# Row sums and a bias moved between TensorE and VectorE, with a new order of the steps

**Trace summary.** How to read it: one execution, slowest core, us unless ns; L and a number is a source line. 1 busy time by engine, 2 the same in 40 slices (tenths; PEclk the granted TensorE clock), 3 DMA queues, 4 the chain that set the end, 5 groups by cost and what they waited for, 6 DMA issues and landing times.

```text
span 171.9 us, 3419 instructions; the slowest of 8 cores (171.1 to 171.9 us)
## 1 busy us (share of the span) xinstructions
PE 165.3 (96%) x1207; PEld 151.4 (88%) x1207; DVE 124.5 (72%) x399; ACT 100.4 (58%) x209; POOL 74.5 (43%) x75
## 2 busy tenths in 40 slices
PE   7999999999999999999999999999999998899991
PEld 7999899789999999988979899988998798788781
DVE  0267599998762892652828964857899899999993
ACT  2055596899268556346865524393551695835482
POOL 0259560319406056071002261618593635657732
PEclk9999999999999999999999999999999999999999
DMA  5899902000001000000000000000000000000024
GB/s 139 227 301 314 307 26 67 0 0 2 0 4 61 0 4 0 0 2 4 0 0 4 0 0 0 6 0 0 2 6 0 0 0 0 4 0 2 0 102 146
DMA packets 4769, 7.42 MB, mean 43 GB/s; under 512 B 656, under 2 KB 2448, under 8 KB 4752
## 3 DMA queue, kind: packets, MB, share of 16 engines
q1 hardware_dynamic: 4320, 6.85, 12.8%
q10 hardware_dynamic: 432, 0.35, 0.9%
HBM read 6.15 MB, written 1.05 MB: 42 GB/s over the span
## 4 chain that ended last, share of the span: by engine, by line
PE 71%; DVE 11%; issue 6%; POOL 6%; ACT 3%; POOLq 1%; DVEq 0%
PE banks L215 13%; PE banks L216 13%; PE banks L217 13%; PE banks L329 8%; PE banks L221 8%; PE banks L554 3%; DVE stats L853 3%; PE banks L376 2%; PE banks L305 2%; PE banks L543 2%; POOL work L1281 2%; POOL work L1292 1%; POOL rstd L1238 1%; DVE mv L859 1%; PE banks L357 1%
## 5 line engine op out<-in xcount | busy, mean ns | idle before, releaser
L221 PE MATMUL banks<-work 128*128 128x128 f32 x192 | 25.6, 279 | 1.5 <-DVE work L1011 1.2
L221 PEld LDWEIGHTS banks<-work 128*128 128x128 f32 x192 | 23.5, 191 | 3.6 <-DVE work L1011 2.4
L1238 POOL TENSOR_TENSOR rstd<-ve,minus_half 128x4 f32<-128x4 f32 x15 | 17.1, 1140 | 20.9 <-DVE ve L863 20.6
L1011 DVE SCALAR_TENSOR_TENSOR work<-banks,row_inv,work 128x128 f32<-128x128 f32 x48 | 13.5, 342 | 3.5 <-PE banks L221 3.0
L329 PE MATMUL banks<-w,work 128*128 128x128 f32 x128 | 15.9, 276 | 0.0
L329 PEld LDWEIGHTS banks<-w,work 128*128 128x128 f32 x128 | 15.3, 192 | 0.6 <-issue 0.2
L226 ACT ACTIVATE halves<-banks 128x512 fp32r<-128x512 f32 x16 | 9.4, 595 | 10.8 <-PE banks L221 10.7
L215 PE MATMUL banks<-halves,wt_hi 128*128 128x512 f32 x36 | 14.9, 415 | 0.2 <-ACT work L688 0.2
L217 PE MATMUL banks<-halves,wt_lo 128*128 128x512 f32 x36 | 14.1, 393 | 0.0
L216 PE MATMUL banks<-halves,wt_hi 128*128 128x512 f32 x36 | 14.1, 392 | 0.0
L608 ACT ACTIVATE work<-work,cols_ident 128x512 f32<-128x512 f32 x16 | 10.7, 715 | 5.6 <-DVE work L842 5.6
(11 more groups left out here) (203 smaller groups left out, 485.6 us busy)
## 6 DMA issues: line engine op xcount, KB each, us to landing
work<-in_at SPq DMA_DIRECT2D x4, 256.0 KB, 6.5
ad<-in_ad SPq DMA_DIRECT2D x4, 256.0 KB, 5.8
work<-in_x SPq DMA_DIRECT2D x3, 256.0 KB, 7.4
out<-work SPq DMA_DIRECT2D x3, 256.0 KB, 2.6
factor_points<-in_even_taps SPq DMA_DIRECT2D x1, 576.0 KB, 8.4
work<-in_odd_taps SPq DMA_DIRECT2D x1, 512.0 KB, 10.3
work<-in_products_ih SPq DMA_DIRECT2D x1, 384.0 KB, 8.3
w<-in_w SPq DMA_DIRECT2D x1, 256.0 KB, 8.5
```

The source lines that it names most:

```text
L221: last = pe.matmul(psum[:, g, :], lhs(g), rhs(g), start=(g == 0), stop=(g == G - 1), skip_group_check=True)
L1011: last = V.scalar_tensor_tensor(out=tile(("t2", "t1", "prop")[n - 1], k)[:, g, :], in0=(bank_a, bank_b, bank_a)[n - 1](k)[:, g, :], scalar ...
L1238: return Q.tensor_tensor(to, base, minus_half[:], ALU.pow)
```

**Old kernel.**

- median of 3 runs: 174.18 us (174.11 to 174.28)
- the profiled execution's own time: 173.73 us
- its span on the slowest core: 171.9 us (cores 171.1 to 171.9)
- TensorE busy: 165.3 us, 96%
- VectorE busy: 124.5 us, 72%
- ScalarE busy: 100.4 us, 58%
- GpSimd busy: 74.5 us, 43%
- chain that ended last: PE 71%, DVE 11%, issue 6%, POOL 6%, ACT 3%
- granted TensorE clock: 0.998 to 1.0 of full speed on every core

**Reference program.**

```python
# x, adj: (128 graphs, 128 nodes, 128), float32
agg = epsilon * x + einsum('bnm,bmd->bnd', adj, x)
h = agg @ W1 + b1                                     # (128, 128, 512)
h = silu(h * rsqrt(mean(square(h), -1) + 1e-6) * rms_weight)
x1 = layernorm(x + h @ W2 + b2)
...
msg = relu(x1 @ w_msg.T + b_msg)                      # second layer
x_nmp = einsum('bnm,bmd->bnd', exp(-dist(x1)), msg)   # with the adjacency as mask
...                                                   # convolutions, a GRU cell, layer norm
...                                                   # third layer: three hops; fourth: two matmuls
```

**Patch.**

`square_sums` transposes the four product tiles into the whole bank, and `mean_square` on VectorE reduces the bank along its 128-element rows before it adds the constant. `messages` has no bias matmul any more; a new VectorE step, `message_sum`, adds the bias row to the bank and writes the message tile, and ScalarE applies Relu on that tile in place. The lists of steps of all engines are put in another order (the beginnings for TensorE and VectorE are shown, and the end of TensorE's). The copy of the bias row into its high and low parts is still made.

```diff
@@ -302,8 +302,7 @@
             def square_sums(k):
                 until(pe, "prod", k)
                 for g in range(G):
-                    last = pe.matmul(bank_a(k)[:, 0, g:g + 1], tile("agg", k)[:, g, :], ones[:, 0:1], start=True,
-                                     stop=True)
+                    last = pe.transpose(bank_a(k)[:, g, :], tile("agg", k)[:, g, :], ident[:])
                 last.then_inc(sem["sums"], 1)
 
...
@@ -370,10 +369,8 @@
                 until(pe, "hc", k)
                 until(pe, "hc_hi", k)
                 pe.wait_ge(set_dve, DVE_ROWS)
-                pe.matmul(bank_b(k), bias_rows[:], over_graphs(msg_b[:]), start=True, stop=False,
-                          skip_group_check=True)
                 for g in range(G):
-                    last = pe.matmul(bank_b(k)[:, g, :], tile("x1", k)[:, g, :], msg_w[:], start=False,
+                    last = pe.matmul(bank_b(k)[:, g, :], tile("x1", k)[:, g, :], msg_w[:], start=(g == 0),
                                      stop=(g == G - 1), skip_group_check=True)
                 last.then_inc(sem["msg_ps"], 1)
...
@@ -554,35 +551,36 @@
 
-            keep_clock(3, 0); keep_clock(3, 1); keep_clock(3, 2); neighbours(0); set_gram(0); set_w1(0)
-            set_gram_b(0); keep_clock(3, 3); gram(0); neighbours(1); keep_clock(3, 4); square_sums(0); neighbours(2)
-            neighbours(3); set_prop(0); spread_rms(0); gram(1); gram(2); hidden(0, 0); hidden(1, 0); hidden(0, 1)
-            square_sums(1); keep_clock(3, 5); hidden(0, 2); gram(3); hidden(0, 3); square_sums(2); spread_rms(1)
-            square_sums(3); down(0, 0); hidden(2, 0); spread_rms(2); down(0, 1); down(0, 2); down(0, 3)
-            hidden(1, 1); hidden(1, 2); hidden(2, 1); spread_rms(3); hidden(2, 2); hidden(3, 0); down(1, 0)
-            hidden(3, 1); hidden(1, 3); hidden(2, 3); x1_t(0); hidden(3, 2); down(1, 1); down(1, 2); conv1(0)
-            hidden(3, 3); down(1, 3); down(2, 0); down(3, 0); messages(0); down(2, 1); down(2, 2); down(2, 3)
...
-            keep_clock_late(1, 1); keep_clock_late(1, 2)
+            keep_clock(3, 0); keep_clock(3, 1); keep_clock(3, 2); keep_clock(3, 3); neighbours(0); set_gram(0)
+            keep_clock(3, 4); set_w1(0); set_gram_b(0); gram(0); neighbours(1); neighbours(2); square_sums(0)
+            hidden(0, 0); gram(1); neighbours(3); spread_rms(0); square_sums(1); set_prop(0); hidden(1, 0)
+            hidden(0, 1); keep_clock(3, 5); spread_rms(1); gram(2); gram(3); hidden(0, 2); square_sums(2)
+            square_sums(3); hidden(0, 3); hidden(1, 1); down(0, 0); spread_rms(2); down(0, 1); spread_rms(3)
+            hidden(1, 2); hidden(2, 0); hidden(3, 0); down(0, 2); hidden(2, 1); down(0, 3); down(1, 0); hidden(1, 3)
+            hidden(3, 1); down(1, 1); hidden(2, 2); hidden(2, 3); hidden(3, 2); hidden(3, 3); x1_t(0); down(1, 2)
+            down(1, 3); down(2, 0); down(2, 1); conv1(0); down(2, 2); down(2, 3); down(3, 0); messages(0); codes(0)
+            down(3, 1); x1_t(1); down(3, 2); odd_taps(0, 0); odd_taps(0, 1); conv1(1); codes(1); even_taps(0, 0)
...
@@ -665,8 +663,8 @@
                 nc.scalar.activation(tile("edge", k), bank_a(k), ACT.Exp, scale=-1.0).then_inc(sem["edge"], 1)
 
             def message(k):
-                until(act, "msg_ps", k)
-                nc.scalar.activation(tile("msg", k), bank_b(k), ACT.Relu).then_inc(sem["msg"], 1)
+                until(act, "msg_sum", k)
+                nc.scalar.activation(tile("msg", k), tile("msg", k), ACT.Relu).then_inc(sem["msg"], 1)
 
...
@@ -833,7 +831,9 @@
 
             def mean_square(k):
                 until(dve, "sums", k)
-                V.tensor_scalar(ms[:, k], bank_a(k)[:, 0, 0:G], sum_b[:], RMS_EPS, ALU.add, ALU.max
+                V.tensor_reduce(square_sum[:, k], bank_a(k), AX_X, ALU.add).then_inc(sem["ms"], 1)
+                dve.wait_ge(sem["ms"], 2 * k + 1)
+                V.tensor_scalar(ms[:, k], square_sum[:, k], sum_b[:], RMS_EPS, ALU.add, ALU.max
                                 ).then_inc(sem["ms"], 1)
...
@@ -945,6 +945,11 @@
                 V.tensor_tensor(tile("right_own", k), over_graphs(factor[:, k, 1, :]),
                                 column("own", 0, G).unsqueeze(2).to_broadcast([P, G, P]), ALU.mult
                                 ).then_inc(sem["right_own"], 1)
+
+            def message_sum(k):
+                until(dve, "msg_ps", k)
+                dve.wait_ge(late_in, 16 * LATE_LOADS)
+                V.tensor_tensor(tile("msg", k), bank_b(k), over_graphs(msg_row), ALU.add).then_inc(sem["msg_sum"], 1)
 
...
@@ -1188,35 +1193,36 @@
             V.tensor_tensor(tile("ae", 0), tile("at", 0), over_graphs(eps0_ident[:]), ALU.add).then_inc(first_ae, 1)
 
 
-            low(0); set_gram(0); set_gram_b(0); product(0); low(1); mean_square(0); set_prop(0); low(2)
-            set_prop_w(0); low(3); product(1); normalise(0, 0); mean_square(1); normalise(0, 1); set_bn(0)
-            product(2); normalise(0, 2); product(3); mean_square(2); set_conv1(0); normalise(0, 3); set_conv2(0)
-            mean_square(3); normalise(1, 0); normalise(2, 0); residual0(0); normalise(1, 2); stats0(0)
-            moments(0, 0); normalise(1, 1); normalise(2, 1); minus_mean(0, 0); apply0(0); normalise(2, 2)
-            normalise(3, 0); normalise(3, 1); normalise(1, 3); normalise(2, 3); x1_low(0); set_both(0)
...
-            last_apply3(3, 0); last_minus_mean(3, 0); last_minus_mean(3, 1); last_apply3(3, 1)
+            low(0); set_gram(0); set_gram_b(0); product(0); low(1); mean_square(0); low(2); product(1); set_prop(0)
+            mean_square(1); set_prop_w(0); set_bn(0); low(3); normalise(0, 1); normalise(0, 0); product(2)
+            product(3); normalise(1, 0); normalise(0, 2); mean_square(2); mean_square(3); normalise(0, 3)
+            normalise(1, 1); set_conv1(0); set_conv2(0); normalise(1, 2); normalise(2, 0); normalise(3, 0)
+            residual0(0); stats0(0); moments(0, 0); normalise(2, 1); normalise(3, 1); normalise(2, 2)
+            minus_mean(0, 0); apply0(0); normalise(1, 3); normalise(2, 3); set_both(0); x1_low(0); residual0(1)
+            normalise(3, 2); stats0(1); normalise(3, 3); row_inverse(0); moments(1, 0); minus_mean(1, 0)
+            conv1_low(0); apply0(1); message_sum(0); set_gates(0); sum_pairs(0); residual0(2); x1_low(1)
+            points(0, 1); stats0(2); points(0, 0); moments(2, 0); pairs_low(0); row_inverse(1); right_parts(0)
...
@@ -1238,7 +1244,7 @@
                 return Q.tensor_tensor(to, base, minus_half[:], ALU.pow)
 
             def rms(k):
-                until(pool, "ms", k)
+                pool.wait_ge(sem["ms"], 2 * (k + 1))
                 powers(ms[:, k], r_rms[:, k]).then_inc(sem["r_rms"], 1)
```

More of the change, by code:

```diff
@@ L56 @@
 s0 s1 s2 s3 down xb y0 stats0 aggr0 ve0 r0 nm0 x1_rows x1_rest x1t x1 x1_hi x1_lo x1s c1 hc hc_hi hc_lo row_sum row_eps row_inv
-row_inv3 pts_ps factor_l factor_r pts_l pts_r pts_hi left right right_own dist msg_ps edge edge_adj msg nmp_ps xn_hi xn_lo
+row_inv3 pts_ps factor_l factor_r pts_l pts_r pts_hi left right right_own dist msg_ps msg_sum edge edge_adj msg nmp_ps xn_hi xn_lo
 pair_sum pairs_hi pairs_lo odd_ps odd_sum added ghn_ps ghn c2_ps c2_sums c2_res xc_hi xc_lo r_gate_ps tr
@@ L189, in graph_layers @@
         row_sum, row_inv, row_inv3 = (sb(n, [P, GROUPS, G]) for n in ("row_sum", "row_inv", "row_inv3"))
-        ms, r_rms = sb("ms", [P, GROUPS, G]), sb("r_rms", [P, GROUPS, G])
+        ms, r_rms, square_sum = (sb(n, [P, GROUPS, G]) for n in ("ms", "r_rms", "square_sum"))
         hc_hi, hc_lo = (sb(n, [P, GROUPS, 2, G, PADDED + 2], F32R) for n in ("hc_hi", "hc_lo"))
@@ L561, in _ @@
-            square_sums(3); down(0, 0); hidden(2, 0); spread_rms(2); down(0, 1); down(0, 2); down(0, 3)
-            hidden(1, 1); hidden(1, 2); hidden(2, 1); spread_rms(3); hidden(2, 2); hidden(3, 0); down(1, 0)
-            hidden(3, 1); hidden(1, 3); hidden(2, 3); x1_t(0); hidden(3, 2); down(1, 1); down(1, 2); conv1(0)
-            hidden(3, 3); down(1, 3); down(2, 0); down(3, 0); messages(0); down(2, 1); down(2, 2); down(2, 3)
-            x1_t(1); odd_taps(0, 0); odd_taps(0, 1); codes(0); codes(1); down(3, 1); even_taps(0, 0); down(3, 2)
@@ new lines, in _ @@
+            hidden(3, 1); down(1, 1); hidden(2, 2); hidden(2, 3); hidden(3, 2); hidden(3, 3); x1_t(0); down(1, 2)
+            down(1, 3); down(2, 0); down(2, 1); conv1(0); down(2, 2); down(2, 3); down(3, 0); messages(0); codes(0)
+            down(3, 1); x1_t(1); down(3, 2); odd_taps(0, 0); odd_taps(0, 1); conv1(1); codes(1); even_taps(0, 0)
+            even_taps(0, 1); messages(1); down(3, 3); both_taps(0, 0); odd_taps(1, 0); odd_taps(1, 1)
+            both_taps(0, 1); distances(0); x1_t(2); even_taps(1, 0); distances(1); even_taps(1, 1); x1_t(3)
@@ new lines, in _ @@
+            gather(0); gate_x(0, Z_GATE); both_taps(1, 0); gather(1); hidden_n(0); conv1(2); conv1(3)
```

(105 more changed lines are left out.)

**Outcome.** New time over old: 1.0129, so slower.

The change made the kernel slower: 176.6 us (median, fastest 176.12) against 174.24 us for the kernel before, a ratio of 1.0129 (95% interval 1.0107 to 1.0151). One of the five runs was disturbed (a lower granted clock on half of the cores, 191.34 us): it counts in the median of 176.6 us but not in the ratio, by which the loss is 2.2 us, and the median of the other four is 176.36 us. The profiled execution took 176.6 us, its slowest core 173.9 us; the slowest core shown for the kernel before took 171.9 us.

A forecast was written before the change was run, and what follows sets the result against it. TensorE was taken to bound the kernel until about 120 us, then a chain over VectorE, GpSimd and ScalarE. The sum was 174.2 - 1.4 - 1.0 + 0.4 = 172.2 us, range 171.0 to 174.2 us.

The forecast's parts named there:

- TensorE sets the time until about 120 us: Up to about 120 us TensorE is the limit, its largest wait on another engine 1.2 us; work leaving it saves time.
- 2.4 us less work on TensorE: Ahead of 120 us: transposes replacing square sums save 1.4 us, four dropped bias matmuls about 1.0 us.
- 5.5 us more on VectorE: Per group, a 512-element reduction and a bias addition, each estimated at 0.69 us, over four groups, on 124.5 us busy.
- 0.4 us charged for what the new order doesn't hide: Delay on two lengthened paths, square sum to reciprocal root and message to Relu, mostly hidden by independent products; 0.4 us remains.
- No added instruction lies behind 120 us: After 120 us a chain over VectorE, GpSimd and ScalarE; earlier start passes almost whole, nothing counted for its new order.
- The strongest way to the other side: VectorE's added work lands where it is full, TensorE waits; 2.8 us on the path gives 174.6 us; slower given 0.15.

**Why the prediction was wrong.**

The forecast was 172.2 us, faster by 2 us; measured were 176.6 us, slower by 2.4 us. The main cause is the new order of the steps: VectorE's list has two four-element steps (`minus_mean`, which need GpSimd's reciprocal root) ahead of large steps that TensorE needs. With these two moved behind them, and one dependent step of ScalarE moved along, the changed kernel took 174.5 us instead of 176.6. What such a step costs is less its wait than its own length: at both places it was recorded for 1.2 us instead of 0.16, from just behind the start of a GpSimd instruction of 512 elements until that one's end. At the first place VectorE was idle for 1.06 us before it, but TensorE's product, which the next large step needs, came no sooner; at the second there was no idle time at all. No run took GpSimd's instruction away, so the hold itself is read from the traces.

Point by point:

- **TensorE sets the time until about 120 us.** Right for the kernel before. The step that failed is the one drawn from it, that what leaves TensorE's queue leaves the time. It held only while VectorE kept up, and VectorE had less than a tenth of its time free from 20 to 40 us.
- **2.4 us less work on TensorE.** Right in its sizes: four transposes take 0.44 us where four square sums took 0.79 us, and the bias matmul of 0.24 us per group is gone.
- **5.5 us more on VectorE.** Right: the row sum took 687 ns and the addition 690 ns, four times each.
- **0.4 us charged for what the new order doesn't hide.** Mis-sized. With the new order and the old computation the kernel took 177.12 us, with both 176.6 us: the replacements bring 0.5 us instead of 2.4 us (0.6 us by the ratios), so 1.9 us were to be charged. With the old order they make the kernel slower, 179.4 us: the row sums alone take it to 177.72 us, the bias additions alone to 175.25 us. At each place TensorE waits for an operand that VectorE now makes later (1.8 us for a normalised hidden value, 0.9 us for an operand of the distances). The wait of 1.8 us was followed by a granted clock of half speed on six of eight cores with the row sums alone: of the 3.5 us that they cost, the cores that kept their clock show about 1.7.
- **No added instruction lies behind 120 us, so the earlier start passes through, and nothing is counted for the new order.** This is the step that turned the sign. With the old computation the new order alone cost 2.9 us (177.12 against 174.24). Nothing is added behind 120 us, but steps change places there, where the chain runs over VectorE and a delay on it counts. At 130.8 us, at the transposes of group 2, the changed kernel has as much TensorE work left as the kernel before had at 130.7 us, and from there it loses 2.0 us: about 1.0 at the residual of the last convolution, 1.0 at the last aggregate of the fourth layer. Moving the two steps gave back 2.1 us (1.8 us by the ratios); putting one of them early into the kernel before, with the GpSimd step that releases it, cost 1.0 us.
- **The strongest way to the other side**, named as VectorE's work coming where it is full, at 174.6 us: the mechanism is real, but half of the 5.5 us on the path was too much for the new order (1.9 us) and too little for the old one, where the kernel became 5.2 us slower although TensorE had 2.4 us less to do; there the fall of the clock on two cores adds to it, which the forecast did not have. The way in which the time in fact ended there, by the order, was not named.

The sum as measured: 174.24 + 2.9 (new order) - 0.5 (replacements in it) = 176.6 us. About 2.1 of the 2.9 us are the two steps (1.8 by the ratios). The rest, 0.8 to 1.1 us, is lost ahead of the transposes of group 2 (on one core that kept its full clock the new order with the old computation reaches them at 131.60 us; the kernel before has the same work left at 130.69); which step costs them was not tried.

**What to carry to other kernels.**

An engine that runs its list in order turns the place of a tiny step into time: put a step that waits for another engine as late as its own reader allows, and look at what stands behind it, not at how long it is. Look also at what the releasing engine starts next: here the small step was held until that ended, which cost more than the waiting. When a change swaps the order of steps, price the order by itself: read, for each moved step, what it waits for and what it holds up. Work taken from the busiest engine and given to one that is nine tenths full in the same stretch came back here as waits, and a wait of 1.8 us was followed by half the clock on some cores.

**What the runs showed of the hardware.**

**A step of 0.16 us that took 1.2 us.** `minus_mean` has four elements a partition and two operands in SBUF, and its median is 0.16 us. When it starts just behind a GpSimd instruction of 512 elements, its record ends with that instruction: in the changed kernel it ran from 160.84 us for 1.22 us, GpSimd's addition from 160.78 us for 1.26 us; at 130.83 us for 1.24 us, beside one from 130.76 us for 1.29 us. The semaphore that it waits for is given by GpSimd, whose next large instruction starts at once, so this meeting is not chance. In five kernels (before, changed, new order with the old computation, both runs with the steps moved), on all eight cores, every `minus_mean` that started with a GpSimd instruction under way was recorded for 0.7 to 1.26 us and ended within 0.03 us of that instruction's end, 104 in all; none of the others took over 0.23 us, two recorded together. That agrees with the Trainium skill, "SBUF — State Buffer", section "Who interferes with whom": a VectorE instruction with two inputs in SBUF contends with a GpSimd instruction that reads SBUF, and whichever issues first keeps the other out for its whole length. No run separates this from another cause of the hold. A wait for GpSimd therefore cost VectorE up to 1.1 us more than the wait itself. The statistics, with one input, were not held in the same way: at 156.74 us four of them took 0.87 us beside a GpSimd addition of 1.28 us:

```profile
156.66 1.28 POOL L1292 TENSOR_TENSOR work<-work,eps_ident 128x512 f32<-128x512 f32 x1
156.74 0.87 DVE L853 BATCH_NORM_STATS2 stats<-work 128x6 f32<-128x128 f32 x4 [0.20 <-POOL work L1287]
```

**The clock after a wait.** With only the row sums put on VectorE in the old order, TensorE waited 1.76 us near 32 us, and on six of eight cores its granted clock then fell to the lower level of 1.2 GHz (0.51 from 34 to 36 us, 0.64 on average from 36 to 38 us on one of them) and came back to 1.00 (2.4 GHz) by 38 us; the median of their spans is 175.7 us against 173.5 us on the two other cores. Those had the same wait: how a core falls on one side or the other the runs don't show. The Trainium skill, "TensorE: Matmul & The Clock Gate", section "What's actually happening", describes a gate that follows how busy the engine has been; the trace agrees in that the fall came behind the wait.

**A matmul of one column is not cheap.** Four float32 calls with one moving column took 0.79 us, four transposes of 128 columns 0.44 us.
